# Key stacks loaded pair by pair, and rows of negated maxima turned by VectorE and written by the sync engine

## The edit

The key stacks of heads 1 to 7 are loaded in four pieces (head 1, heads 2 and 3, 4 and 5, 6 and 7) in place of two (head 1, heads 2 to 7), and each piece has its own semaphore. The second piece is issued ahead of the second query store. The turn of the negated maxima moves from TensorE, which wrote into one of the three PSUM banks of the second pass, to VectorE, which turns blocks of 32 by 32 straight from SBUF to SBUF. It does so for head n - 1 after group 6 of head n's first pass; the turn for head n was on TensorE after unit 6 of head n - 1. The sync engine writes the rows, in four transfers for each head (one for each of the four query heads of a group) in place of one that ScalarE issued. The wait in `max_scores`, `pe.wait_ge(k_in[n > 1], 16 * PARTS)`, is unchanged: head 1 waits for the first piece, heads 2 to 7 for the second, which now holds heads 2 and 3 alone.

```diff
-HEADS_LOADED = [slice(1, 2), slice(2, NKV)]
+HEADS_LOADED = [slice(max(2 * c, 1), 2 * c + 2) for c in range(PAIRS)]
...
 # sync engine
+def store_neg(n):
+    sp.wait_ge(neg_turned, n)
+    for h in range(GH):
+        to = q_stack[n % SLOTS][STACK:STACKM, :].rearrange("m (g c) -> m g c", c=GCOLS)[:, :, h * GR:(h + 1) * GR]
+        sp.dma_start(to, neg_max_t[h * GR:h * GR + PARTS * ST, n % 2, :]).then_inc(neg_in[n % SLOTS], 16)
...
 load_q(0)
 load_k(0)
+load_k(1)
 store_q(1)
 load_q(1)
-load_k(1)
+load_k(2)
+load_k(3)
+store_neg(1)
 store_q(2)
 load_q(2)
 store_q(3)
 for c in range(QC):
     sp.wait_ge(q_stored[c], 16 * PARTS)
 sp.wait_ge(v_done, HALVES)
 load_wo(0)
 load_wo(1)
 load_q(3)
+store_neg(2)
 for n in range(2, NKV):
     if n + 1 < NKV:
-        sp.wait_ge(neg_in[(n + 1) % SLOTS], neg_count(n + 1))
+        store_neg(n + 1)
...
 # ScalarE
-def neg_rows(n):
-    s = n % SLOTS
-    i = RING_AT["turn", n, 0]
-    act.wait_ge(ring_filled, i + 1)
-    if n >= 2:
-        act.wait_ge(neg_in[(n - 1) % SLOTS], neg_count(n - 1))
-    act.activation(neg_max_t[:, :], ring_ps[i % ERING][0:PARTS * ST, 0:P // 2].bitcast(BF16), ACT.Copy
-                   ).then_inc(ring_read, 1)
-    act.wait_ge(ring_read, i + 1)
-    act.dma_start(q_stack[s][STACK:STACKM, :].rearrange("m (g c) -> m g c", c=GCOLS), neg_max_t[:, :]
-                  ).then_inc(neg_in[s], 16)
...
 # VectorE
+def turn_neg(n):
+    dve.wait_ge(neg_split, 5 * (n + 1))
+    if n > 2:
+        dve.wait_ge(neg_in[(n - 2) % SLOTS], neg_count(n - 2))
+    dve.transpose(neg_max_t[:, n % 2, :], neg_max[:, :, :].rearrange("p m g -> p (m g)")).then_inc(neg_turned, 1)
...
     max_unit(n, g)
+    if g == TURN_AFTER and n >= 2:
+        turn_neg(n - 1)
...
+turn_neg(NKV - 1)
...
 # TensorE
-def turn(n):
-    i = RING_AT["turn", n, 0]
-    ring_room(i)
-    pe.wait_ge(neg_split, 5 * (n + 1))
-    pe.transpose(ring_ps[i % ERING][0:PARTS * ST, 0:P // 2].bitcast(BF16), neg_max[:, :, :].rearrange("p m g -> p (m g)"),
-                 ident16[:, :]).then_inc(ring_filled, 1)
...
-    if e == TURN_AFTER and n + 1 < NKV:
-        turn(n + 1)
```

More of the change, by code:

```diff
@@ L46 @@
 SLOTS = 4
+PAIRS = NKV // 2
 INTER = 1376
@@ L75 @@
 NU, NS = len(UNITS), len(STEPS)
-TURN_AFTER = 6
+ROWS_A_GROUP = 4
+TURN_AFTER = ST - 2
 def inter_rows(i):
@@ L95, in width, with ring_at @@
     return COLS - GCOLS * t
[L98 to L103, removed]
-            if e == TURN_AFTER and n + 1 < NKV:
[L105 to L110, removed]
+def ring_at(n, e):
+    return NU * n + e
 LAST_UNIT = {j: max(e for e in range(NU) if UNITS[e][0] == j) for j in range(NS)}
@@ L180, in build @@
         max_rest = sb("max_rest", [P, 2, ST])
-        neg_max = sb("neg_max", [P, PARTS, ST], BF16)
-        neg_max_t = sb("neg_max_t", [PARTS * ST, P], BF16)
+        neg_max = sb("neg_max", [P, ROWS_A_GROUP, ST], BF16)
+        neg_max_t = sb("neg_max_t", [P, 2, GR], BF16)
         o_vals = sb("o_vals", [P, 2, OWN])
@@ L285, in build @@
         q_stored = [sem(f"q_stored{c}") for c in range(QC)]
-        k_in = [sem(f"k_in{late}") for late in range(2)]
+        k_in = [sem(f"k_in{c}") for c in range(PAIRS)]
         q_in = [sem(f"q_in{s}") for s in range(2)]
@@ L292, in build @@
         neg_split = sem("neg_split")
+        neg_set = sem("neg_set")
+        neg_turned = sem("neg_turned")
         ring_filled = sem("ring_filled")
@@ L351, in neg_count @@
         def neg_count(n):
-            return 16 * (n // SLOTS + (n % SLOTS > 0))
+            return 16 * GH * (n // SLOTS + (n % SLOTS > 0))
         def wait_parts(engine, r):
@@ L382, in store_k, with load_k @@
                              ).then_inc(k_stored[c], 16)
[L384 to L387, removed]
+            def load_k(pair):
+                heads = HEADS_LOADED[pair]
+                if pair == 0:
+                    for c in range(HALVES):
+                        sp.wait_ge(k_stored[c], 16)
                 row = 0
@@ L391, in load_k @@
                            k_dram[:, :, 0, :].rearrange("n d t -> d n t"))[:, heads, :]
-                    sp.dma_start(k_stack[row:row + terms * HD, heads, :], src).then_inc(k_in[late], 16)
+                    sp.dma_start(k_stack[row:row + terms * HD, heads, :], src).then_inc(k_in[pair], 16)
                     row += terms * HD
@@ L542, in split_neg_max @@
                     pool.wait_ge(neg_split, base)
+                    pool.wait_ge(neg_set, 1)
                 if n >= 2:
-                    pool.wait_ge(ring_filled, RING_AT["turn", n - 1, 0] + 1)
+                    pool.wait_ge(neg_turned, n - 1)
                 pool.tensor_scalar(parts[0], mx, -1.0, None, ALU.mult).then_inc(neg_split, 1)
@@ L615, in _ @@
             pool.memset(mask[:, 0:SEQ - P], 0.0).then_inc(const_set, 1)
+            pool.memset(neg_max[:, :, :].rearrange("p m g -> p (m g)"), 0.0).then_inc(neg_set, 1)
             identity(ident16, 2)
@@ L714, in exp_unit @@
                 j, tiles = UNITS[e]
-                i = RING_AT["exp", n, e]
+                i = ring_at(n, e)
                 if j != UNITS[e - 1][0] or e == 0:
@@ L801, in _ @@
             copy_v(1)
[L802 to L805, removed]
+            for n in range(NKV):
+                for e in range(NU):
                     if n >= 1 and e == LAST_UNIT[0] + 1:
@@ L971, in stack_queries @@
                 if n >= SLOTS:
-                    dve.wait_ge(ring_filled, RING_AT["exp", n - SLOTS, NU - 1] + 1)
+                    dve.wait_ge(ring_filled, ring_at(n - SLOTS, NU - 1) + 1)
                 dve.tensor_copy(q_stack[s][0:STACK, :].rearrange("p (g h r) -> p h g r", h=GH, r=GR),
                                 q_rows[c % 2][:, n % 2, :, :].rearrange("p h (g r) -> p h g r", r=GR)).then_inc(stack_done, 1)
+            def turn_neg(n):
[3 more added lines that the diff above has]
+                dve.transpose(neg_max_t[:, n % 2, :], neg_max[:, :, :].rearrange("p m g -> p (m g)")).then_inc(neg_turned, 1)
             swap = [(i + HD) % 32 for i in range(32)]
@@ L1245, in ring_room @@
                     pe.wait_ge(v_copied, 2 * (i + 1))
-            def turn(n):
-                i = RING_AT["turn", n, 0]
-                ring_room(i)
-                pe.wait_ge(neg_split, 5 * (n + 1))
-                pe.transpose(ring_ps[i % ERING][0:PARTS * ST, 0:P // 2].bitcast(BF16), neg_max[:, :, :].rearrange("p m g -> p (m g)"),
-                             ident16[:, :]).then_inc(ring_filled, 1)
             def exp_scores(n, e):
-                i, s = RING_AT["exp", n, e], n % SLOTS
+                i, s = ring_at(n, e), n % SLOTS
                 ring_room(i)
@@ L1272, in times_values @@
                 tiles = list(dict.fromkeys(t for t, _, _ in STEPS[j]))
-                pe.wait_ge(ring_read, RING_AT["exp", n, LAST_UNIT[j]] + 1)
+                pe.wait_ge(ring_read, ring_at(n, LAST_UNIT[j]) + 1)
                 if j == 0 and n == 0:
```

## What the kernel has to compute

```python
# x: [2, 1024, 512] float32; 32 query heads, 8 key/value heads, head dim 16
def attn(h):
    q, k, v = rope(split(h @ Wq.T)), rope(split(h @ Wk.T)), split(h @ Wv.T)
    k, v = repeat(k, 4), repeat(v, 4)
    logits = where(causal, q @ k.T / sqrt(16), min_float)
    return merge(softmax(logits) @ v) @ Wo.T
def ffn(h):                                   # inner size 1376
    return (silu(h @ w_gate.T) * (h @ w_up.T)) @ w_down.T
x = x + attn(layernorm(x))
x = x + ffn(layernorm(x))
```

## Baseline

| | |
|---|---|
| median of 3 runs | 199.26 us (199.06 to 203.57) |
| span of the profiled execution, slowest core | 198.4 us (cores 193.3 to 198.4) |
| TensorE busy | 166.3 us, 84% |
| VectorE busy | 121.4 us, 61% |
| ScalarE busy | 103.7 us, 52% |
| GpSimd busy | 86.2 us, 43% |
| chain that ended last | PE 55%, DMA 16%, DVE 8%, POOL 6%, issue 6%, SPq 5%, ACT 3% |

### One profiled run, no edit

How to read it: one execution, slowest core, us unless ns; L and a number is a source line. 1 busy time by engine, 2 the same in 40 slices (tenths; PEclk the granted TensorE clock), 3 DMA queues, 4 the chain that set the end, 5 groups by cost and what they waited for, 6 DMA issues and landing times.

```text
span 198.4 us, 3847 instructions; the slowest of 8 cores (193.3 to 198.4 us)
## 1 busy us (share of the span) xinstructions
PE 166.3 (84%) x1388; PEld 111.7 (56%) x1388; DVE 121.4 (61%) x279; ACT 103.7 (52%) x219; POOL 86.2 (43%) x130
## 2 busy tenths in 40 slices
PE   5379986899407998959999996989679999999993
PEld 4267765586102443314344342555379999999992
DVE  2389698696714494965769956934843555664222
ACT  3389536815401687735597776665574444343121
POOL 8892579302060263462054627645000555666300
PEclk9999999999955999985999999999979999999998
DMA  5998000574880013449092950484200451000002
GB/s 126 280 288 285 2 5 0 191 147 113 158 141 1 1 43 94 116 128 297 21 241 85 241 184 3 143 229 132 85 3 0 106 134 41 0 0 2 3 0 106
DMA packets 21728, 20.71 MB, mean 104 GB/s; under 512 B 2461, under 2 KB 16285, under 8 KB 21709
## 3 DMA queue, kind: packets, MB, share of 16 engines
q1 hardware_dynamic: 21520, 20.42, 37.7%
q10 hardware_dynamic: 189, 0.04, 0.1%
HBM read 18.32 MB, written 2.10 MB: 103 GB/s over the span
## 4 chain that ended last, share of the span: by engine, by line
PE 55%; DMA 16%; DVE 8%; POOL 6%; issue 6%; SPq 5%; ACT 3%; ACTq 0%; POOLq 0%
PE banks L1394 17%; PE banks L1264 8%; PE banks L1406 8%; PE banks L1287 7%; PE banks L1237 7%; DMA k_stack<-k_rows_dram 6%; DMA q_stack<-neg_max_t 4%; DMA x_in<-in_x_keys 3%; DMA q_rows_dram<-q_parts 3%; PE banks L1305 2%; SPq L407 2%; DVE stats L865 2%; PE banks L1267 1%; SPq L398 1%; PE banks L1293 1%
## 5 line engine op out<-in xcount | busy, mean ns | idle before, releaser
L964 DVE CUSTOM_DVE_ANT_0 masked<-banks,mask 128x1024 bf16<-128x1024 f32 (+3 forms) x64 | 46.3, 752 | 21.6 <-PE banks L1237 21.3
L724 ACT ACTIVATE probs<-banks 128x512 f32<-128x512 f32 (+3 forms) x88 | 42.8, 524 | 31.7 <-PE banks L1267 26.3
L1264 PE MATMUL banks<-q_stack,k_stack 115*128 115x512 bf16 (+1 forms) x96 | 32.1, 350 | 4.5 <-DMA q_stack<-neg_max_t 3.0
L1237 PE MATMUL banks<-k_stack,q_stack 112*128 112x512 bf16 (+1 forms) x96 | 27.2, 354 | 10.3 <-DMA k_stack<-k_rows_dram 8.2
L1394 PE MATMUL banks<-xn_hi,up_hi 128*128 128x256 f32 (+1 forms) x88 | 25.5, 290 | 0.1
L1394 PE MATMUL banks<-xn_lo,up_hi 128*128 128x256 f32 (+1 forms) x88 | 25.4, 288 | 0.0
L1394 PE MATMUL banks<-xn_hi,up_lo 128*128 128x256 f32 (+1 forms) x88 | 25.3, 288 | 0.0
L1287 PE MATMUL banks<-probs,v_all 128*32 128x256 f32 (+7 forms) x448 | 24.7, 305 | 0.0
L584 POOL CAST wd_hi<-wd_raw 128x512 fp32r<-128x512 f32 (+1 forms) x8 | 9.7, 1211 | 29.6 <-PE banks L1406 29.6
L1264 PEld LDWEIGHTS banks<-q_stack,k_stack 115*128 115x128 bf16 x96 | 9.5, 99 | 22.1 <-ACT probs L724 9.5
L1237 PEld LDWEIGHTS banks<-k_stack,q_stack 112*128 112x128 bf16 x96 | 8.6, 104 | 19.5 <-DMA k_stack<-k_rows_dram 8.5
(11 more groups left out here) (158 smaller groups left out, 340.6 us busy)
## 6 DMA issues: line engine op xcount, KB each, us to landing
up_raw<-in_wgu_t SPq DMA_DIRECT2D x10, 512.0 KB, 6.2
wd_raw<-in_wd_t SPq DMA_DIRECT2D x10, 256.0 KB, 3.0
x_in<-in_x_keys SPq DMA_DIRECT2D x8, 256.0 KB, 6.9
q_rows<-q_rows_dram SPq DMA_DIRECT2D x8, 192.0 KB, 3.7
k_stack<-k_rows_dram SPq DMA_DIRECT2D x2, 576.0 KB, 9.4
w_raw<-in_wqkv_t SPq DMA_DIRECT2D x1, 1024.0 KB, 10.8
wo_raw<-in_wo_t SPq DMA_DIRECT2D x4, 256.0 KB, 3.8
k_rows_dram<-k_parts SPq DMA_DIRECT2D x2, 384.0 KB, 3.2
```

The source lines that it names most:

```text
L724: act.activation(probs[:, (NS * n + j) % PRING, at:at + cols], ring_ps[i % ERING][:, 0:cols], ACT.Exp, scale=SCALE).then_inc(ring_read, 1)
L964: dve.tensor_tensor_reduce(masked[:, i % MRING, 0:w], max_ps[:, b0:b0 + w], mask[:, SEQ - w:], 1.0, NEG, ALU.add, ALU.max, maxima[:, n % 2 ...
L1237: mm = pe.matmul(max_ps[:, b0 + k0:b0 + k1], q_stack[s][0:STACK, g * GCOLS:(g + 1) * GCOLS], k_stack[0:STACK, n, k0:k1], start=True, stop= ...
L1264: mm = pe.matmul(ring_ps[i % ERING][:, at:at + cols], k_stack[0:STACKM, n, t * P:(t + 1) * P], q_stack[s][0:STACKM, q0:q0 + cols], start=T ...
```

## On the chip

Slower: a run takes 3.8% more time than it did.

The changed kernel takes 207.02 us (median of 5 runs, 206.83 to 211.14), the kernel before 199.06 us beside it (5 runs). The ratio is 1.0375, 95% interval 1.0331 to 1.0419: slower by 3.75%. The medians lie 8.0 us apart.
Two lines of the profile's page of the kernel after: busy time by engine, and the chain that ended last by engine.

What follows compares the result with a forecast made beforehand. The prediction took TensorE, in fixed order, to be bound by when inputs land. Head 2 +7, head 3's old wait -1, later issues +2, turn and copy -0.5 gave +7.5, from 199.26 to 206.8 us, range 202.5 to 210.

Steps and rivals of the forecast that it cites:

- head 2 starts 7 us later than before, net of the earlier restart: Sync engine, head 2: row writes behind query store and loads land near 89, 11.5 us more, less 4.5 carried over.
- the earlier restart saves 5.5 us, set by the second query stack at about 55: TensorE's standstill until keys land at 60.89: smaller key pieces let it restart at about 55, 5.5 us saved.
- head 1's rows land about 1 us late: Head 1: its negated maxima pass VectorE and four issues of about 0.6 us, landing about 1 us late.
- head 3 loses its old wait, 1 us back, and heads 3 to 7 each wait 0.4 us longer, 2 us in all: Heads 3 to 7: head 3's old wait goes, -1 us; four issues replace one of 0.73, +2 us.
- 0.5 us back for TensorE's turn and ScalarE's copy: All heads: TensorE's turn and ScalarE's copy go, a few tenths a head, mostly off the path; -0.5 us in the sum.
- head 2's rows land in time after all and the kernel takes 195 us: Head 2: query store and load run far ahead of head 1's end, the 5.5 us remain; faster by over 2%: 0.06.

## Afterwards

### Why the prediction was right, and which of its terms were off

**The main cause.** The changed kernel takes 207.0 us against 199.1 because the row writes of one head, head 2, were put on the sync engine behind the fourth query store, two wo loads and the fourth query load, and that store needs query parts that are made only at the end of head 1. The rows were turned at 70.6 us; the first write went out at 81.3; TensorE waited 12.2 us for them. With those four writes issued ahead of the fourth query store, and nothing else altered, the kernel took 198.7 us: 8.4 us back.

That equals the measured loss only because two other parts of the change nearly cancel. The key stacks loaded in pieces, put alone into the kernel before, took it from 199.3 to 193.7 us, a gain of 5.6. Beside that kernel the one with the early row writes is 5.0 us slower, and that is what the rows' new path (turn on VectorE, four writes a head from the sync engine) still costs when head 2's writes are issued early; with two of the four writes moved to ScalarE's queue 3.9 of the 5.0 came back (194.8 us). So of the change: -5.6 for the key pieces, +8.4 for the place of head 2's writes, +5.0 for the new path, together +7.8.

The Trainium skill, page "DMA: Bandwidth & Descriptors", section "Anatomy of one DMA — SWDGE (gpsimd) path", says of DMA engines in general that they do not wait on semaphores; the sequencer that issues the transfer does, ahead of the dispatch. The trace of these writes, which the sync engine issues, agrees: the turned rows lay ready for 10.7 us while the sync engine worked through the statements ahead of them and their waits.

**Forecast: head 2 starts 7 us later than before, net of the earlier restart.** Right in mechanism and nearly in size: 8.1 us later on the slowest core, 6.3 by the medians of the eight cores. The row writes were set at 0.6 us each, after the neighbouring loads; they took 0.70 to 0.83, 3.10 us for the four in place of 2.4.

**Forecast: the earlier restart saves 5.5 us, set by the second query stack at about 55.** The size came out by the medians of the eight cores, 60.6 before and 55.2 after, 5.4 us; on the slowest core TensorE restarted at 56.6 in place of 60.9, 4.3 us. The path was not complete. The query stack was copied at 54.96 on the slowest core, as forecast, but TensorE restarted 1.7 us later: what had been left out is that VectorE first has to read two more groups of head 1's maxima behind that copy before the score banks come free. The saving reaches the end of the kernel: with the key pieces alone in the old kernel the time was 193.7 us against 199.3.

**Forecast: head 1's rows land about 1 us late.** Wrong on seven of the eight cores: head 1 waited at most 0.1 us there. On the slowest core the first stretch behind the restart ran at a granted clock of 0.50 (57 to 63 us, the 1.2 GHz level), which gave the rows time. Core 2, whose clock behind the restart was 1.00 up to head 1, did wait, 1.56 us. On the slowest core 1 us was lost all the same, but not to the rows, and that it equals the forecast is luck: from the restart to head 1 it needed 8.6 us, where the slowest core of the kernel before needed 7.6.

**Forecast: head 3 loses its old wait, 1 us back, and heads 3 to 7 each wait 0.4 us longer, 2 us in all.** Net this forecast 1 us more loss from head 2 to head 7; measured were 0.4 us on the slowest core (8.1 us later at head 2, 8.5 at head 7) and 2.2 us by the medians of the eight cores. The term that was mis-sized is the price of four issues: on the slowest core each of heads 3 to 7 waits 1.1 to 1.4 us for its rows, where in the kernel before head 3 waited 2.4 and heads 4 to 7 not at all. Heads 5 and 6 start 1.2 and 0.6 us further behind their predecessors than before; head 4 starts 1.7 us closer, as head 3 had run at a granted clock of 0.71 in the kernel before and ran at 1.00 in the changed one, which hides part of the loss. That the wait is one of issuing was shown by halving the writes on the sync engine, with the other half on ScalarE's queue, in the kernel with head 2's writes issued early: the waits of heads 4 to 7 disappeared, that of head 2 fell from 3.2 to 1.5 us, and the time fell from 198.7 to 194.8 us. The Trainium skill, page "DMA: Bandwidth & Descriptors", section "Issuing engines are not separate DMA queues", says that issuing from several engines saves only the sequencer's time, usually small beside the transfer. That the sequencer's time is saved agrees with the runs. Here it isn't small: at head 4 four issues took 3.0 us, and the last transfer landed 1.74 us after its issue began.

**Forecast: 0.5 us back for TensorE's turn and ScalarE's copy.** No run measured this alone. Behind head 7 the changed kernel needs 20.2 us to the feed-forward part where the kernel before needed 21.3; how much of that 1.1 us is the missing turn is open.

**The rival, that head 2's rows land in time after all and the kernel takes 195 us,** needed the query store to run far ahead of head 1's end. It was issued at 74.8 us, 1.4 us behind the last product that TensorE made before its wait for head 2's rows.

That the forecast of 206.8 us came so close to 207.0 is in part luck: errors cancelled. On the slowest core head 2 came 1.1 us later than forecast, but between head 2 and the feed-forward part 0.7 us were given back where 0.5 us more had been forecast.

### What to carry to other kernels

When a transfer moves to an engine that issues in program order, look first at what stands ahead of it, and at what each of those waits for, and only then at what it costs itself: one that waits for late work holds back all behind it, however small and however long ready. Issue short writes that the next stage needs ahead of any store that hangs on the stage's end. Count the price of issuing as well: four writes a head in place of one, on one engine, cost 3.9 us that a second queue gave back. Take a change of two halves apart before judging it: here one was worth 5.6 us and the other cost 12.1.

### What the runs showed of the hardware that was not expected

A write of 24 rows of 32 bf16 values takes longer to issue than a load of 192 KB: 0.70 to 0.86 us in the changed kernel against about 0.6 for a query load, on the same engine. Splitting one write of 6 KB into four thus took 3.0 us of issuing, against 0.73 us for the one write on ScalarE's queue in the kernel before.

A wait of 1.57 us was followed by a granted clock of 0.57 over the next 4 us (head 3 of the kernel before with the key pieces alone), and a wait of 3.19 us by 0.50 over 5.1 us (head 2 of the changed kernel with head 2's rows issued early), while waits of 1.16, 1.39 and 1.59 us at heads 3, 4 and 6 of the latter kernel left it at 1.00. So the length of a wait does not decide alone. In the changed kernel the 12.2 us wait was followed by 0.61 over 6 us, so behind this one long wait the clock was no lower than behind the short ones:

```profile
57.00:63.00 6.00, 6.00 (x31) 2.00 (x30) 3.45 (x9) 2.16 (x5) 3.85 (x9) 0.50 0.05 11
85.60:91.60 6.00, 6.00 (x49) 2.44 (x49) 2.93 (x9) 3.59 (x8) 1.34 (x6) 0.61 0.00 0
97.10:103.00 5.90, 5.90 (x65) 2.68 (x66) 5.05 (x15) 4.43 (x10) 3.04 (x8) 1.00 0.94 266
```

These are windows of the changed kernel: stretch, length, busy time of PE, PEld, DVE, ACT and POOL, granted clock, DMA share, GB/s. Behind the wait of 12.2 us 49 products were made in 6.00 us, against 65 in 5.90 us behind one of 1.35.
